# Cross-attention and a routed feed-forward block: the softmax maxima from high parts alone, in products of 64 rows, two at a time

## Chip, cores and metric

The kernel runs on one core of one Trainium2 chip. The metric is the device time of one execution in microseconds, from several runs; the median counts.

## What is computed

Two batches, 512 tokens (latents) of width 128, a context of 154 rows for each. One attention layer with 16 heads of 64 and one feed-forward layer with 16 routed experts and a shared one:

```python
x = x + xattn(ctx, mask, layernorm(x), gm, bm, gl, bl, Wq, Wk, Wv, Wo)
x = x + ffn(layernorm(x), gate_w, gate_bias, w1, w2, w3, ws1, ws2, ws3)

def xattn(features, masks, latents, ...):
    xf, lat = layernorm(features) * gm + bm, layernorm(latents) * gl + bl
    q, kv = lat @ Wq, concatenate([xf, lat])            # 512 queries, 154 + 512 keys
    k, v = kv @ Wk, kv @ Wv                             # 16 heads of 64
    sim = einsum('bhqd,bhfd->bhqf', q * 64 ** -0.5, k)
    sim = sim - stop_gradient(max(sim, axis=-1))
    sim = where(mask, sim, -inf)
    return (softmax(sim) @ v) @ Wo
```

The maximum of a row is taken away ahead of the softmax. It cancels in the quotient: any number near the maximum gives the same result up to rounding.

## The kernel before

**Units.** The attention is done in 16 units: 2 batches by 8 pairs of heads. Within a pair, head 0 has its numbers in rows 0 to 63 of the projections, head 1 in rows 64 to 127. The five engines run the same sequence of units, in loops of two units (buffers with the numbers 0 and 1), and meet at semaphores.

**High and low parts.** Queries and keys are split in a rounded high part (type fp32r, one pass on TensorE) and the rest, the low part. A score is the sum of high x high, low x high and high x low. For that, `QA` holds a head's high part of the queries in rows 0 to 63 and the low part in rows 64 to 127, and `KA` the high part of the keys twice; one product of `KA` and `QA` over 128 rows gives (high + low) x high. `KB` and `QB` (64 rows and two more) hold the low part of the keys, the high part of the queries, and in the two rows the negative maxima of both heads, so that a second product adds the third term and takes the maximum away.

**One unit u on TensorE** (`unit`, L1047). In this order:
1. `project_q` and `project_k` for unit u+1 (L936 to L938), between them `max_rows` (L989): four turns that bring the maxima of unit u into two rows;
2. `weigh_values` of unit u-1 (L1028): probabilities by values, in twelve products for half of the columns each, and `denominators` of unit u-1 (L1037), which wait for the sums of the probabilities on GpSimd (`sum_done`);
3. the eleven score tiles of unit u (`score_tile`, L1011 and L1012, two products of 512 columns each; the first has four), which ACT turns into probabilities (`exp_tile`, L430 to L435). Tile n waits till the exponential of tile n-2 has left its bank;
4. between the score tiles: `project_v` for unit u+1 (L955, L957) behind tile 1, the eight steps of the maxima of unit u+1 (`max_scores`, L981), and `project_out` of unit u-1 (L1043).

Each step of `max_scores` takes 128 queries of one head and gives two products of 336 columns (half of the keys each) over the 128 rows of `KA` and `QA`, into the two banks of psM or psJ in turn. VectorE reduces both banks to one number for each query (`maxima`, L681). Step n waits for the reduction of step n-2, step 1 also for `v_copy` on ACT, which frees psJ.

**The other engines.** ACT, per unit: the rows of the maxima (L442), the high parts of queries (`q_high`, L392) and keys (`k_high`, L400) for each head, the rounded weights (L492), the exponentials, and between the second and the third of them the values (`v_copy`, L417 and L420). VectorE: the low parts (`q_low` L650, `k_low` L659), the quotient of unit u-1 (`norm_out`, L666 to L675), the eight reductions, and the sum into the result (`add_out`, L687). GpSimd: the sums of the probabilities (L331, L336, L341); they start when five exponentials are done. SP issues all transfers in one order (L225 to L266): in `move_parts`, two copies of the high parts of the keys into rows 64 to 127 of `KA` and one of the queries into `QB`. In unit 0 ACT makes these copies itself (`k_copy` L412, `q_copy` L405).

**Behind the attention** comes the feed-forward part: chunks of experts with three products each for two projections (L911 to L913), a small one of 48 rows that spreads the weights of the experts (`spread`, L920), and the product down (L931).

Of the kernel before, what the change touches and what calls it, by code (L numbers as in the profile page):

```python
# [5 lines left out]
F32 = mybir.dt.float32  # L6
F32R = mybir.dt.float32r
# [7 lines left out]
P = 128  # L15
# [31 lines left out]
def build(nc, ctx, xt, xT, cx, mask, maskT, lngb, wqkv, wo, gate_w, gate_b, w1, w3, w2, ws2, ident, sel, own, out):  # L47
# [41 lines left out]
    nm = sb("nm", [P, QT, 2])  # L89

# [7 lines left out]
    rden = sb("rden", [P, S])  # L98
# [3 lines left out]
    w1s = sb("w1s", [P, W13])  # L102
    w3s = sb("w3s", [P, W13])
# [30 lines left out]
    def pb(name, banks):  # L134
# [21 lines left out]
    k_own, q_own, k_moved, den_turned, den_inv = (  # L156
        sem(n) for n in ("k_own", "q_own", "k_moved", "den_turned", "den_inv"))
    q_moved = [sem(f"q_moved{par}") for par in range(2)]
# [40 lines left out]
    def _(sp):  # L199
# [162 lines left out]
    def _(act):  # L362
# [31 lines left out]
        def k_high(u, nb, h):  # L394
            if h == 0:

                act.wait_ge(k_done, u + 1)
            dst = KA[nb][0:DH, h, RW * h:RW * h + KEYS]
            src = psJ[DH * h:DH * h + DH, K_AT + (RW if h == 0 else 0):][:, 0:KEYS]
            nc.scalar.activation(dst, src, ACT.Copy).then_inc(k_hi, 1)  # L400

        def q_copy(u, nb, h):

            act.wait_ge(q_hi, 2 * u + h + 1)
            nc.scalar.activation(QB[nb][0:DH, h, :], QA[nb][0:DH, h, :].bitcast(F32), ACT.Copy).then_inc(q_own, 1)  # L405

        def k_copy(u, nb, h):

            act.wait_ge(k_hi, 2 * u + h + 1)
            dst = KA[nb][DH:P, h, RW * h:RW * h + KEYS]  # L410
            src = KA[nb][0:DH, h, RW * h:RW * h + KEYS]
            nc.scalar.activation(dst, src.bitcast(F32), ACT.Copy).then_inc(k_own, 1)  # L412
# [83 lines left out]
        q_high(0, 0)  # L496
        inputs_high(0)
        k_high(0, 0, 0)
        k_high(0, 0, 1)
        k_copy(0, 0, 0)  # L500
        k_copy(0, 0, 1)
# [3 lines left out]
        q_copy(0, 0, 0)  # L505
        q_copy(0, 0, 1)
# [10 lines left out]
        inputs_high(1)  # L517
        unit(1, 1, 0)
# [50 lines left out]
    def _(dve):  # L569
# [76 lines left out]
        def q_low(u, nb):  # L646
            for h in range(2):

                dve.wait_ge(q_hi, 2 * u + h + 1)
                last = nc.vector.tensor_tensor(QA[nb][DH:P, h, :], psM[DH * h:DH * h + DH, 0:S],  # L650
                                               QA[nb][0:DH, h, :].bitcast(F32), ALU.subtract)
            last.then_inc(q_lo, 1)

        def k_low(u, nb):
            for h in range(2):
                dve.wait_ge(k_hi, 2 * u + h + 1)
                cols = slice(RW * h, RW * h + KEYS)
# [205 lines left out]
    def _(pe):  # L863
# [390 lines left out]
```

## Time and profile before

| | us |
|---|---|
| median of 3 runs (lowest, highest) | 431.91 (431.72, 434.67) |
| the profiled execution: time / span in the trace | 433.32 / 431.6 |
| PE busy (matmuls; modelled ends) | 384.1 |
| PEld busy (weight loads) | 231.6 |
| DVE busy | 273.7 |
| ACT busy | 222.9 |
| POOL busy | 222.0 |

The span runs from the first to the last instruction in the trace; the time of the execution has 1.7 us around it. Busy times of TensorE overlap: matmuls are pipelined, and a weight load runs under the matmul ahead of it. Busy shares are means over the whole span; how the work of the units hangs together is seen only in the timeline and in the chain of waits.

### The profile page before, as it was taken

The page shows a single profiled execution, that of the slowest core. Times are in us where ns is not written, and L with a number is a line of the kernel's source. Part 1 is how long each engine was busy: PE and PEld are TensorE (multiplying, and loading weights), DVE is VectorE, ACT ScalarE, POOL GpSimd, SP SyncE. Part 2 cuts the span into 40 slices and gives each one's busy share as a digit, 9 for nine tenths or more (in the row PEclk, how much of TensorE's full clock was granted, in tenths as well). Part 3 has the DMA queues.
Part 4 walks back from the last instruction along what each step waited for, and adds up shares of the span by engine and source line. Part 5 has one row for each costly group of instructions (what it writes and reads, how often), then busy time and mean ns, then how long its engine had stood idle before and what let it go on. Part 6 is the DMA issues. An engine that isn't in the chain of part 4 may idle for free.

```text
span 431.6 us, 5446 instructions
## 1 busy us (share of the span) xinstructions
PE 384.1 (89%) x1729; PEld 231.6 (54%) x1729; DVE 273.7 (63%) x461; ACT 222.9 (52%) x391; POOL 222.0 (51%) x153
## 2 busy tenths in 40 slices
PE   0779599999999999999999999999999846898897
PEld 0447357465665747474656656474746323354453
DVE  5857856565756758475667566584757385558643
ACT  3667247474745556565747464564646530336121
POOL 4383836573939384755748393937556482000000
PEclk9968799999999999999999999999999986999899
DMA  6503020202022130202020211302020000000000
GB/s 196 144 12 75 2 56 26 62 19 64 26 56 60 25 71 24 58 24 56 26 63 20 62 48 32 74 24 56 13 56 6 1 8 0 0 2 0 24 0 25
DMA packets 14773, 17.25 MB, mean 40 GB/s; under 512 B 2493, under 2 KB 11185, under 8 KB 14755
## 3 DMA queue, kind: packets, MB, share of 16 engines
q1 hardware_dynamic: 14467, 16.96, 16.0%
q8 instruction: 9, 0.15, 0.2%
q10 hardware_dynamic: 288, 0.07, 0.1%
q14 instruction: 9, 0.07, 0.1%
HBM read 7.40 MB, written 0.52 MB: 18 GB/s over the span
## 4 chain that ended last, share of the span: by engine, by line
issue 45%; PE 21%; POOL 20%; DVE 8%; ACT 4%; DMA 1%; POOLq 1%; DVEq 0%
POOL SUM L331 8%; POOL SUM L336 5%; POOL SUM L341 4%; PE psO L1028 2%; POOL wq_lo L315 2%; PE psX L931 2%; PE psT L1011 1%; PE psO L931 1%; PE psM L911 1%; PE psT L920 1%; PE psT L1012 1%; PE psX L1037 1%; DVE nm L681 1%; PE psJ L955 1%; PE psJ L913 1%
## 5 line engine op out<-in xcount | busy, mean ns | idle before, releaser
L341 POOL TENSOR_TENSOR SUM<-SUM,PR 128x1024 f32<-128x1024 f32 x48 | 113.5, 2365 | 5.3 <-ACT PR L435 0.9
L435 ACT ACTIVATE PR<-psT 128x512 f32<-128x512 f32 x128 | 76.1, 597 | 40.8 <-PE psT L1012 40.8
L331 POOL TENSOR_TENSOR SUM<-PR 128x1024 f32<-128x1024 f32 x16 | 38.0, 2372 | 109.4 <-ACT PR L435 109.4
L1011 PE MATMUL psT<-QA,KA 128*128 128x512 f32 x192 | 86.4, 450 | 2.5 <-ACT PR L435 0.2
L1012 PE MATMUL psT<-QB,KB 66*128 66x512 f32 x192 | 77.0, 401 | 0.0
L1028 PE MATMUL psO<-PR,V 128*64 128x512 f32 x320 | 71.4, 592 | 0.0
L681 DVE TENSOR_REDUCE nm<-psM 128x1 f32<-128x672 f32 x64 | 54.8, 857 | 18.3 <-PE psM L981 18.3
L681 DVE TENSOR_REDUCE nm<-psJ 128x1 f32<-128x672 f32 x64 | 54.9, 857 | 9.6 <-PE psJ L981 8.4
L1011 PEld LDWEIGHTS psT<-QA,KA 128*128 128x128 f32 x192 | 36.6, 191 | 26.3 <-issue 15.5
L430 ACT ACTIVATE PRr<-psT,kbias 128x512 f32<-128x512 f32 x16 | 11.0, 688 | 71.4 <-PE psT L1012 71.4
L650 DVE TENSOR_TENSOR QA<-psM,QA 64x512 fp32r<-64x512 f32 x32 | 22.1, 690 | 40.6 <-ACT QA L392 40.4
L1028 PEld LDWEIGHTS psO<-PR,V 128*64 128x64 f32 x320 | 23.0, 137 | 45.8 <-issue 45.8
L336 POOL TENSOR_TENSOR SUM<-SUM,PRr 26x512 f32<-26x512 f32 x32 | 41.0, 1282 | 2.5
L1012 PEld LDWEIGHTS psT<-QB,KB 66*128 66x128 f32 x192 | 36.7, 191 | 5.8 <-issue 3.6
L666 DVE STREAM_TRANSPOSE dturn<-psX 128x512 f32<-128x512 f32 x16 | 11.5, 717 | 43.4 <-PE psX L1037 43.4
L981 PE MATMUL psJ<-KA,QA 128*128 128x336 f32 x128 | 33.2, 341 | 5.5 <-DVE nm L681 5.5
L981 PE MATMUL psM<-KA,QA 128*128 128x336 f32 x128 | 32.2, 333 | 2.6 <-ACT KA L412 1.7
L981 PEld LDWEIGHTS psJ<-KA,QA 128*128 128x128 f32 x128 | 22.7, 195 | 16.0 <-DVE nm L681 7.5
L552 ACT ACTIVATE sil<-psM 128x512 f32<-128x512 f32 (+1 forms) x18 | 10.7, 597 | 34.1 <-PE psJ L913 34.1
L659 DVE TENSOR_TENSOR KB<-psJ,KA 64x672 fp32r<-64x672 f32 x32 | 27.3, 854 | 0.7
L981 PEld LDWEIGHTS psM<-KA,QA 128*128 128x128 f32 x128 | 22.3, 192 | 8.4 <-issue 1.9
L400 ACT ACTIVATE KA<-psJ 64x672 fp32r<-64x672 f32 x32 | 23.2, 726 | 1.3 <-PE psJ L1145 0.5
(195 smaller groups left out, 592.6 us busy)
## 6 DMA issues: line engine op xcount, KB each, us to landing
KA<-KA SPq DMA_DIRECT2D x30, 168.0 KB, 2.5
QB<-QA SPq DMA_DIRECT2D x15, 256.0 KB, 3.3
wqk<-in_wqkv SPq DMA_DIRECT2D x16, 128.0 KB, 2.2
wv<-in_wqkv SPq DMA_DIRECT2D x16, 64.0 KB, 1.8
wop<-in_wo SPq DMA_DIRECT2D x16, 64.0 KB, 1.8
w1s<-in_w SPq DMA_DIRECT2D x1, 544.0 KB, 4.5
w3s<-in_w SPq DMA_DIRECT2D x1, 544.0 KB, 6.1
x_tok<-in_xt SPq DMA_DIRECT2D x2, 256.0 KB, 3.6
```

What stands on the lines that cost most here:

```text
L331: nc.gpsimd.tensor_tensor(s[:, :, :], pr[:, 0], pr[:, 1], ALU.add).then_inc(sum_step, 1)
L336: nc.gpsimd.tensor_tensor(s[r, h, :], s[r, h, :], rest[r, :], ALU.add).then_inc(sum_step, 1)
L341: nc.gpsimd.tensor_tensor(s[:, :, :], s[:, :, :], pr[:, t], ALU.add)\
L400: nc.scalar.activation(dst, src, ACT.Copy).then_inc(k_hi, 1)
L435: last = nc.scalar.activation(PR[par][:, (n - 1) // 2, (n - 1) % 2, :], src, ACT.Exp, scale=SCALE)
L650: last = nc.vector.tensor_tensor(QA[nb][DH:P, h, :], psM[DH * h:DH * h + DH, 0:S], QA[nb][0:DH, h, :].bitcast(F32), ALU.subtract)
L659: last = nc.vector.tensor_tensor(KB[nb][0:DH, h, cols], src, KA[nb][0:DH, h, cols].bitcast(F32), ALU.subtract)
L681: nc.vector.tensor_reduce(nm[:, n % QT, n // QT:n // QT + 1], psMJ[n % 2][:, :, 0:HALF], AX.XY, ALU.max, negate=True).then_inc(max_done, 1)
L981: last = nc.tensor.matmul((psM, psJ)[n % 2][:, 512 * a:512 * a + HALF], QA[par][:, h, P * t:P * t + P], KA[par][:, h, lo:lo + HALF], start ...
L1011: nc.tensor.matmul(dst, KA[par][:, h, lo:lo + P], QA[par][:, h, :], start=j == 0, stop=False)
L1012: last = nc.tensor.matmul(dst, KB[par][:, h, lo:lo + P], QB[par][:, h, :], start=False, stop=j == len(parts) - 1)
L1028: last = nc.tensor.matmul(psO[cols, :], v, p, start=j == 0, stop=j == KT)
```

## The change

The high parts are rounded once for both heads, over 128 rows, into two new buffers `QH` and `KH` (one each, for all units). The maxima are taken from products of `KH` and `QH` alone: step n takes 128 queries and one half of the keys, head 0 in rows 0 to 63 and head 1 in rows 64 to 127, two products of 336 columns over 64 rows each, into two banks. VectorE's reduction gives two numbers (one per head) for each step into `nm2`, and a new one, `join_maxima`, puts the two halves of the keys together behind the last step. `QA`, `KA` and `QB` get their high parts by eight DMA copies per unit from `QH` and `KH`, in unit 0 too; the first score tile of a unit waits for them, and ACT waits for the copies of unit u before it rounds those of unit u+1. `rden` now shares its buffer with `dturn`, `w1s` and `w3s` share one with the probabilities, with a wait for `w13_low` ahead of unit 1.

```diff
+    nm2 = sb("nm2", [P, QT, 2, 2])
+    QH = sb("QH", [P, S], F32R)
+    KH = sb("KH", [P, KC], F32R)
...
-    rden = sb("rden", [P, S])
+    rden = dturn
...
         def move_parts(u):
 
             par = u % 2
+            sp.wait_ge(k_hi, u + 1)
             for h in range(2):
-                cols = slice(RW * h, RW * h + KEYS)
-                sp.wait_ge(k_hi, 2 * u + h + 1)
-                sp.dma_start(KA[par][DH:P, h, cols].bitcast(F32), KA[par][0:DH, h, cols].bitcast(F32)).then_inc(k_moved, 16)
-            sp.wait_ge(q_hi, 2 * u + 2)
-            sp.dma_start(QB[par][0:DH, :, :].bitcast(F32), QA[par][0:DH, :, :].bitcast(F32)).then_inc(q_moved[par], 16)
+                cols, at = slice(RW * h, RW * h + KEYS), RW - RW * h
+                src = KH[DH * h:DH * h + DH, at:at + KEYS].bitcast(F32)
+                for lo in (0, DH):
+                    sp.dma_start(KA[par][lo:lo + DH, h, cols].bitcast(F32), src).then_inc(moved[par], 16)
+            sp.wait_ge(q_hi, u + 1)
+            for h in range(2):
+                src = QH[DH * h:DH * h + DH, :].bitcast(F32)
+                for dst in (QA, QB):
+                    sp.dma_start(dst[par][0:DH, h, :].bitcast(F32), src).then_inc(moved[par], 16)
...
         load_qk(1)
+        move_parts(0)
         load_v(1)
...
-        def q_high(u, nb):
+        def q_high(u):
 
             act.wait_ge(q_done, u + 1)
-            for h in range(2):
-                nc.scalar.activation(QA[nb][0:DH, h, :], psM[DH * h:DH * h + DH, 0:S], ACT.Copy).then_inc(q_hi, 1)
...
+            nc.scalar.activation(QH[:, :], psM[:, 0:S], ACT.Copy).then_inc(q_hi, 1)
+
+        def k_high(u):
+
+            act.wait_ge(k_done, u + 1)
+            nc.scalar.activation(KH[:, :], psJ[:, K_AT:K_AT + KC], ACT.Copy).then_inc(k_hi, 1)
...
             rows(u, par)
-            q_high(u + 1, other)
-            k_high(u + 1, other, 0)
-            k_high(u + 1, other, 1)
+
+            act.wait_ge(moved[par], 64 * (u + 2 - par))
+            q_high(u + 1)
+            k_high(u + 1)
...
-                nc.vector.tensor_reduce(nm[:, n % QT, n // QT:n // QT + 1], psMJ[n % 2][:, :, 0:HALF], AX.XY, ALU.max,
+                nc.vector.tensor_reduce(nm2[:, n // 2, :, n % 2:n % 2 + 1], psMJ[n % 2][:, :, 0:HALF], AX.X, ALU.max,
                                         negate=True).then_inc(max_done, 1)
+
+        def join_maxima(u):
+
+            dve.wait_ge(max_done, (u + 1) * 2 * QT)
+            nc.vector.tensor_reduce(nm[:, :, :], nm2[:, :, :, :], AX.X, ALU.min).then_inc(nm_done, 1)
...
         def max_scores(u, par, n, first=False):
-            h, t = divmod(n, QT)
+            t, a = divmod(n, 2)
             if n == 0:
 
                 pe.wait_ge(q_lo, u + 1)
-                if first:
-                    pe.wait_ge(k_own, 2)
-                else:
-                    pe.wait_ge(k_moved, 32 * u)
+                pe.wait_ge(k_hi, u + 1)
...
-            for a in range(2):
-                lo = RW * h + HALF * a
-                last = nc.tensor.matmul((psM, psJ)[n % 2][:, 512 * a:512 * a + HALF], QA[par][:, h, P * t:P * t + P],
-                                        KA[par][:, h, lo:lo + HALF], start=True, stop=True)
+            for h in range(2):
+                rows, at = slice(DH * h, DH * h + DH), RW - RW * h + HALF * a
+                last = nc.tensor.matmul((psM, psJ)[n % 2][:, 512 * h:512 * h + HALF], QH[rows, P * t:P * t + P],
+                                        KH[rows, at:at + HALF], start=True, stop=True)
             last.then_inc(sm_done, 1)
 
         def max_rows(u):
 
-            pe.wait_ge(max_done, (u + 1) * 2 * QT)
+            pe.wait_ge(nm_done, u + 1)
...
                 pe.wait_ge(rows_out, u + 1)
-                if first:
-                    pe.wait_ge(q_own, 2)
-                else:
-                    pe.wait_ge(q_moved[par], 8 * (u + par))
+                pe.wait_ge(moved[par], 64 * (u + 2 - par))
```

On TensorE the order stays. At the end of a unit, before the change (the last step of the maxima, the last score tile, the next projection of the queries, the turn of the maxima):

```order
L981 MATMUL psJ<-KA,QA 128x336 [waits max_done]
L981 MATMUL psJ<-KA,QA 128x336
L1011 MATMUL psT<-QA,KA 128x512 [waits exp_done]
L1012 MATMUL psT<-QB,KB 128x512
L936 MATMUL psM<-kv_hi,wq_hi 128x512 [waits max_done,wq_low]
L937 MATMUL psM<-kv_lo,wq_hi 128x512
L938 MATMUL psM<-kv_hi,wq_lo 128x512
L989 MATMUL psX<-idf,nm 2x128 [waits max_done]
```

After it, at the same place:

```order
L973 MATMUL psJ<-KH,QH 128x336 [waits max_done]
L973 MATMUL psJ<-KH,QH 128x336
L1000 MATMUL psT<-QA,KA 128x512 [waits exp_done]
L1001 MATMUL psT<-QB,KB 128x512
L931 MATMUL psM<-kv_hi,wq_hi 128x512 [waits max_done,wq_low]
L932 MATMUL psM<-kv_lo,wq_hi 128x512
L933 MATMUL psM<-kv_hi,wq_lo 128x512
L981 MATMUL psX<-idf,nm 2x128 [waits nm_done]
```

Nothing has moved; the two products of the step take `KH` and `QH` (64 rows each, where `KA` and `QA` have 128), and the turn of the maxima waits for `nm_done`.

On VectorE, the end of a unit and the start of the next before (the reductions behind `add_out`, the low parts):

```order
L687 TENSOR_TENSOR acc<-acc,psX 128x512
L681 TENSOR_REDUCE nm<-psJ 128x1
L681 TENSOR_REDUCE nm<-psM 128x1
L681 TENSOR_REDUCE nm<-psJ 128x1
L650 TENSOR_TENSOR QA<-psM,QA 64x512 x2
L659 TENSOR_TENSOR KB<-psJ,KA 64x672 x2
```

and after:

```order
L680 TENSOR_TENSOR acc<-acc,psX 128x512
L669 TENSOR_REDUCE nm<-psJ 128x2
L669 TENSOR_REDUCE nm<-psM 128x2
L669 TENSOR_REDUCE nm<-psJ 128x2
L675 TENSOR_REDUCE nm<-nm 128x8
L639 TENSOR_TENSOR QA<-psM,QH 64x512 x2
L647 TENSOR_TENSOR KB<-psJ,KH 64x672 x2
```

One reduction more stands behind the last step, and each step's reduction gives two numbers.

On SP, the transfers of one unit before (weights of queries and keys, the copies, the weights of the values and of the output):

```order
L231 DMA wqk<-in_wqkv 128x256
L249 DMA KA<-KA 64x672 x2
L251 DMA QB<-QA 64x1024
L236 DMA wv<-in_wqkv 128x128
L241 DMA wop<-in_wo 128x128
```

and after:

```order
L232 DMA wqk<-in_wqkv 128x256
L252 DMA KA<-KH 64x672 x4
L257 DMA QA<-QH 64x512
L257 DMA QB<-QH 64x512
L257 DMA QA<-QH 64x512
L257 DMA QB<-QH 64x512
L237 DMA wv<-in_wqkv 128x128
L242 DMA wop<-in_wo 128x128
```

Eight copies stand where three stood, ahead of the same two loads.

## Rows read from the trace of the kernel before

**Rows 1.** The chain of waits, 197 to 230 us (start us, us, what)
```profile
207.49 2.37 POOL SUM L331
...
227.35 2.37 POOL SUM L331
```

**Rows 2.** Timeline of one unit (start us, us, engine line operation xcount [idle <-releaser])
```profile
200.19 1.08 PE L1037 MATMUL psX<-SUM,ones 128*64 128x512 f32 x4 [0.32 <-POOL SUM L341]
...
205.33 0.57 PE L981 MATMUL psJ<-KA,QA 128*128 128x336 f32 x2
...
206.04 0.19 PEld L1011 LDWEIGHTS psT<-QA,KA 128*128 128x128 f32 x1 [0.42 <-ACT PR L433]
...
206.62 0.47 PE L981 MATMUL psM<-KA,QA 128*128 128x336 f32 x2
...
206.93 0.39 PE L1011 MATMUL psT<-QA,KA 128*128 128x512 f32 x1
...
207.40 0.47 PE L981 MATMUL psJ<-KA,QA 128*128 128x336 f32 x2
207.49 2.37 POOL L331 TENSOR_TENSOR SUM<-PR 128x1024 f32<-128x1024 f32 x1 [6.76 <-ACT PR L435]
...
211.36 0.47 PE L981 MATMUL psJ<-KA,QA 128*128 128x336 f32 x2
...
211.87 0.86 DVE L681 TENSOR_REDUCE nm<-psJ 128x1 f32<-128x672 f32 x1
...
212.85 0.60 PE L989 MATMUL psX<-idf,nm 128*2 128x128 f32 x4
...
215.27 4.46 PE L1028 MATMUL psO<-PR,V 128*64 128x512 f32 x20
...
216.56 1.38 SPq L249 DMA_DIRECT2D KA<-KA  x2
...
220.05 1.08 PE L1037 MATMUL psX<-SUM,ones 128*64 128x512 f32 x4 [0.32 <-POOL SUM L341]
```

**Rows 3.** Timeline, TensorE in unit 1, where it does not wait for POOL
```profile
56.61 4.46 PE L1028 MATMUL psO<-PR,V 128*64 128x512 f32 x20
...
60.90 1.03 PE L1037 MATMUL psX<-SUM,ones 128*64 128x512 f32 x4
```

**Rows 4.** Timeline, TensorE around L920 in the feed-forward part
```profile
373.37 0.50 PE L911 MATMUL psM<-x_hi,w_hi 128*128 128x512 f32 x1
...
373.70 0.40 PE L912 MATMUL psM<-x_lo,w_hi 128*128 128x512 f32 x1
...
378.17 0.40 PE L913 MATMUL psJ<-x_hi,w_lo 128*128 128x512 f32 x1
...
378.49 0.49 PE L920 MATMUL psT<-cparts,sel_r 48*128 48x512 f32 x1
...
378.91 1.12 PE L1043 MATMUL psX<-on,wop 128*128 128x512 f32 x2
```

**Rows 5.** The view of line L920: idle time ahead of it, us and times
```profile
  issue: 6.3, 16
```

**Rows 6.** The view of tile gmx: ns min/median/max, start of the first and last
```profile
L761 DVE TENSOR_REDUCE gmx<-sm_ x2: 220/220/220, 349.8 to 395.7; 128x16 f32<-128x64 f32 x2
```

**Rows 7.** DMA issues (KB each, median us from issue to landing)
```profile
KA<-KA SPq DMA_DIRECT2D x30, 168.0 KB, 2.5
```

**Rows 8.** Timeline of the first maxima
```profile
18.94 1.72 DVE L659 TENSOR_TENSOR KB<-psJ,KA 64x672 fp32r<-64x672 f32 x2
...
21.20 0.55 PE L981 MATMUL psM<-KA,QA 128*128 128x336 f32 x2 [1.70 <-ACT KA L412]
...
21.78 0.86 DVE L681 TENSOR_REDUCE nm<-psM 128x1 f32<-128x672 f32 x1 [1.12 <-PE psM L981]
...
23.59 0.80 POOL L309 TENSOR_SCALAR x_tok<-x_tok,mv,sd 128x128 f32<-128x128 f32 x1 [6.72 <-DVE sd L592]
```

**Rows 9.** Timeline, the denominators in the last unit
```profile
339.42 1.08 PE L1037 MATMUL psX<-SUM,ones 128*64 128x512 f32 x4 [1.02 <-POOL SUM L341]
```

More of the change, by code:

```diff
@@ L101, in build @@
     gbias = sb("gbias", [P, E_N])
-    w1s = sb("w1s", [P, W13])
-    w3s = sb("w3s", [P, W13])
+    w1s, w3s = (PR[1][:, :, :, :].rearrange("p k h s -> p (k h s)")[:, W13 * k:W13 * k + W13] for k in range(2))
     w13_hi = sb("w13_hi", [P, 2, W13], F32R)
@@ L155, in build @@
     sm_done, mrow_done, st_done, pv_done = sem("sm_done"), sem("mrow_done"), sem("st_done"), sem("pv_done")
-    k_own, q_own, k_moved, den_turned, den_inv = (
-        sem(n) for n in ("k_own", "q_own", "k_moved", "den_turned", "den_inv"))
-    q_moved = [sem(f"q_moved{par}") for par in range(2)]
+    den_turned, den_inv, nm_done = (sem(n) for n in ("den_turned", "den_inv", "nm_done"))
+    moved = [sem(f"moved{par}") for par in range(2)]
     den_done, wo_done = sem("den_done"), sem("wo_done")
@@ L386, in _ @@
         last.then_inc(consts_ready, 1)
-        def q_high(u, nb):
+        def q_high(u):
             act.wait_ge(q_done, u + 1)
-            for h in range(2):
-                nc.scalar.activation(QA[nb][0:DH, h, :], psM[DH * h:DH * h + DH, 0:S], ACT.Copy).then_inc(q_hi, 1)
[L394 to L412, printed above, removed]
+            nc.scalar.activation(QH[:, :], psM[:, 0:S], ACT.Copy).then_inc(q_hi, 1)
+        def k_high(u):
+            act.wait_ge(k_done, u + 1)
+            nc.scalar.activation(KH[:, :], psJ[:, K_AT:K_AT + KC], ACT.Copy).then_inc(k_hi, 1)
         def v_copy(u, nb, bank):
@@ L495, in _ @@
         act.wait_ge(pre_pool, PREP_POOL)
-        q_high(0, 0)
+        q_high(0)
         inputs_high(0)
[L498 to L501, printed above, removed]
+        k_high(0)
         deviations(1, 0, QT, 5)
         v_copy(0, 0, psT)
-        q_copy(0, 0, 0)
-        q_copy(0, 0, 1)
         weights_high(1)
@@ L517, in _ @@
         inputs_high(1)
+        act.wait_ge(w13_low, 2)
         unit(1, 1, 0)
@@ L646, in q_low @@
         def q_low(u, nb):
+            dve.wait_ge(q_hi, u + 1)
             for h in range(2):
-                dve.wait_ge(q_hi, 2 * u + h + 1)
-                last = nc.vector.tensor_tensor(QA[nb][DH:P, h, :], psM[DH * h:DH * h + DH, 0:S],
-                                               QA[nb][0:DH, h, :].bitcast(F32), ALU.subtract)
+                rows = slice(DH * h, DH * h + DH)
+                last = nc.vector.tensor_tensor(QA[nb][DH:P, h, :], psM[rows, 0:S], QH[rows, :].bitcast(F32), ALU.subtract)
             last.then_inc(q_lo, 1)
         def k_low(u, nb):
+            dve.wait_ge(k_hi, u + 1)
             for h in range(2):
-                dve.wait_ge(k_hi, 2 * u + h + 1)
-                cols = slice(RW * h, RW * h + KEYS)
-                src = psJ[DH * h:DH * h + DH, K_AT + (RW if h == 0 else 0):][:, 0:KEYS]
-                last = nc.vector.tensor_tensor(KB[nb][0:DH, h, cols], src, KA[nb][0:DH, h, cols].bitcast(F32),
-                                               ALU.subtract)
+                rows, at = slice(DH * h, DH * h + DH), RW - RW * h
+                last = nc.vector.tensor_tensor(KB[nb][0:DH, h, RW * h:RW * h + KEYS], psJ[rows, K_AT + at:K_AT + at + KEYS],
+                                               KH[rows, at:at + KEYS].bitcast(F32), ALU.subtract)
             last.then_inc(k_lo, 1)
@@ L707, in unit @@
             maxima(u + 1, range(5, 2 * QT))
+            join_maxima(u + 1)
         def token_stats(b):
@@ L732, in _ @@
         maxima(0, range(2, 2 * QT))
+        join_maxima(0)
         dve.wait_ge(ld_w, 16)
@@ L990, in max_rows, with score_tile @@
             last.then_inc(mrow_done, 1)
-        def score_tile(u, par, n, first=False):
+        def score_tile(u, par, n):
             bank = (par * STU + n) % 2
@@ L1062, in unit @@
                 denominators(u - 1, other, u + 1)
-            score_tile(u, par, 0, first=not prev)
+            score_tile(u, par, 0)
             if not prev:
```

## The prediction, made before the changed kernel was run

> **What bounds the kernel now.** I read the chain of waits first, then one unit in the timeline, then the two places where TensorE changes the shape of its tiles. The chain repeats, once per unit, the same GpSimd sums: the first sum of one unit starts at 207.49 and that of the next at 227.35, so a unit lasts 19.86 us [rows 1]. It closes through TensorE: the sums end, the denominators L1037 start after a wait of 0.32 us for POOL (200.19 and 220.05), then come score tiles, values, exponentials, and the first sum, which waits for ACT, 6.76 us of idle in all [rows 2]. So POOL is last at L1037. But TensorE is close behind. In unit 1, where it doesn't wait, L1037 starts 60.90 - 56.61 = 4.29 us after the first of the last 20 records of the value products [rows 3]; those start at 215.27 in my unit, so TensorE could have been at L1037 at 219.56 and loses only 220.05 - 219.56 = 0.49 us [rows 2]. That margin decides the case: a change that takes time from TensorE inside the unit gains nothing, and one that adds over 0.49 us is paid 13 times (L1037 of unit 1 to that of unit 14).
>
> **The change, part by part.** *Maximum products.* Each unit has eight steps; in a step TensorE leaves the score tiles, does two products of 336 columns, and comes back. Now a step takes 206.93 - 206.62 = 0.31 us, 0.155 a product [rows 2]. After the change the two products take 64 rows each, in the two halves of the array, with scores over all 128 rows on either side. No row shows such a pair, but one shows the same tile alone: L920, 48 rows, one product of 512 columns, among products over 128 rows. It starts 378.49 - 378.17 = 0.32 us after the product ahead; the next starts 378.91 - 378.49 = 0.42 us later; and the first product after it takes 373.70 - 373.37 = 0.33 us to its successor [rows 4], where products of this size without a change of tile take 0.235 (two score products 207.40 - 206.93 = 0.47) [rows 2]. From the product ahead to the second one behind that is 0.32 + 0.42 + 0.33 = 1.07 us, against 2 x 0.235 without a visit: the visit costs 0.60 us, although its product is one of 0.235. All 16 weight loads of L920 stood behind such an idle time, 6.3 us in all [rows 5]: the load isn't pulled ahead of the running product, going in or coming out. For 336 columns I take off 0.235 - 0.155 = 0.08: 0.52 us. Whether the second product runs beside the first or behind it is open. The nearest row is that of the denominators, which share the array by columns: L1037 is two products in four records and takes 1.08 us [rows 2], L1043, one product over all columns in two records, 1.12 [rows 4]. Two at a time cost no more than one, and I take 0.52 for a visit: 0.52 - 0.31 = 0.21 us more than now. The ends: 0.155 if the change of tile cost nothing (0.155 less than now), and 0.52 + 0.155 = 0.68 if the two ran one behind the other (0.37 more).
>
> The Trainium skill (TensorEngine Tiling, Key Properties) says that changing the tiling mode, not just the tile, drains TensorE, and its table of speedups gives up to 2x for a contraction of 64 or less. The gaps around L920 agree with the first. By the table alone a step would fall to 0.155 us, by the drain it rises to 0.52.
>
> Of the eight visits, the first two lie ahead of the score tile that waits for ACT: its load stands idle 0.42 us, till 206.04, while TensorE had started the second step at 205.33 and was free at 205.64 [rows 2]. So 0.40 us of theirs is covered; 2 x 0.21 = 0.42 is, within 0.02. The other six lie in the open: 6 x 0.21 = 1.26 us. VectorE covers none of it: a step with two score products at 0.235 and a visit takes 0.47 + 0.52 = 0.99 us, longer than its reduction of 0.86 [rows 2].
>
> *Joining the maxima.* A new small reduction on VectorE, from 16 to 8 numbers a row; the nearest is 0.22 us [rows 6]. Behind it waits the turn of the maxima (L989). Now the last reduction runs 0.51 us after its products (211.36, 211.87) and L989 starts at 212.85 [rows 2]. After: 0.45 + 0.86 + 0.04 + 0.22 + 0.12 = 1.69 us from the start of the last products; TensorE itself comes there after 0.34 for the way out (0.42 less the 0.08), 0.33 for the first score product, 0.235 for the second and three projections at 0.235, 1.61. Wait 0.08 us; I take 0.1, with nothing to cover it.
>
> *Rounding over 128 rows.* ACT makes two copies over 128 rows for four over 64. They lie beside the value products, behind which ACT has to wait for L1037 and the first score tile anyway; VectorE starts its low parts behind the first copy as before. Zero. Before the first of the two ACT now waits for the copies by DMA of the unit before, and its eleven exponentials stand queued behind that. Those copies are issued by 222 (below), and ACT's next rounding comes behind L989 of the next unit, at 212.85 + 19.86 = 232.7 [rows 2]: ten us of cover.
>
> *Copies by DMA.* Eight per unit instead of three, 1184 KB instead of 592. SP issues two in 1.38 us from 216.56 [rows 2], so eight end near 222; behind them on SP stands the load of the V weights, which waits for the value projection three score tiles behind L1037 anyway. One lands 2.5 us after its issue [rows 7], so all by about 225, and the next unit's score tiles read them behind L1037 at 220.05 + 19.86 = 239.9: zero, with some 15 us of cover. The maxima no longer wait for them, but that wait wasn't last.
>
> *Start.* The first maxima wait 1.70 us for ACT's copy KA (21.20) and the chain runs on to POOL at 23.59. That copy goes; next late is VectorE's low part of K, which ends at 18.94 + 1.72 = 20.66, before the first reduction (now 21.78) [rows 8]: 1.1 us earlier. Unit 0 gives most of it back: three visits in the open ahead of VectorE's context block and one behind it, 0.84. I keep -0.2. The aliases of buffers and the waits for them meet finished work: zero.
>
> *Sum.* Per unit 1.26 + 0.02 + 0.1 - 0.49 = 0.89 us, times 13 = 11.6. From unit 14 to the last, L1037 waits 1.02 us for POOL [rows 9]: 1.26 + 0.1 - 1.02 = 0.3 more. 11.6 + 0.3 - 0.2 = +11.7 us. The profiled execution took 433.3 us (span 431.6 and 1.7 around it): 445.0. It lies 1.4 above the median of the runs, 431.9; on that scale 443.6, I say 443.5.
>
> **The rivals.**
> - *One behind the other.* The halves don't overlap: 0.37 per visit. Six are 2.22, the first two 0.74 - 0.40 = 0.34: 2.22 + 0.34 + 0.1 - 0.49 = 2.17, times 13 = 28.2, and 1.3 at the end: 431.9 + 29.3 = 461. For it: no row shows two products stacked by rows. Against: the denominators, stacked by columns, do overlap [rows 2, 4].
> - *The change of tile is hidden; not slower.* If the weights of the half tiles were loaded under the running score product, a step would be shorter than now, TensorE would wait longer at L1037, and POOL's 19.86 us would stay: only the start gains, 431.9 - 1.1 = 430.8. It decides once a visit costs under 0.31 + (0.49 - 0.1) / 6 = 0.375 us. For it: TensorE pulls loads ahead everywhere among equal tiles (L981 at 206.62 has no idle time ahead of it [rows 2]). Against: 16 of 16 loads of L920 [rows 5].
> - *The copies come late.* If the eight copies took over 15 us longer than now, the score tiles would wait for the rest, 13 times; at 1 us each 445 without any visit. The three of now leave SP idle for most of the unit: hardly likely.
>
> The Trainium skill (TensorE: Matmul & The Clock Gate, Part 3) says that products in different row groups start about 4 ns apart; by it the first rival falls away and the sum above stands. No row here shows it.
>
> **How the numbers follow.** Forecast 0.67 (437 to 452 for visits of 0.44 to 0.60), one behind the other 0.13, hidden 0.16, copies late 0.02, and 0.02 for a gain that I don't see, since POOL's loop is untouched. A measurement of this kernel tells about 1% from no change, 4.3 us. Of hidden, 0.15 fall within 1% and 0.01 to faster, with the 0.02: 0.03; the other three are slower: 0.82. The range is 432 to 460: it leaves out the better half of the hidden case and the upper half of the first rival.
>
> **What would show it.** Right: a unit of about 20.7 us; idle time marked as issue ahead of the weight loads of both the maxima and the score products behind them; no wait for POOL at L1037; the two maximum products starting together. Wrong in the visit: score products spaced at 0.235 right up to the maxima, and the POOL wait grown to over 1 us. Wrong in the pair: the second product 0.15 us behind the first. Wrong altogether: a wait for a DMA ahead of a unit's first score tile.

## The result, and the profile after

The changed kernel takes 445.08 us (median of 4 runs, 444.11 to 446.57), the kernel before 432.96 us in the runs beside it: the ratio is 1.028, with an interval of 1.024 to 1.032. The change makes the kernel 2.8% slower.

| us, profiled execution | before | after |
|---|---|---|
| time / span in the trace | 433.32 / 431.6 | 446.57 / 443.4 |
| PE busy | 384.1 | 403.8 |
| PEld busy | 231.6 | 212.0 |
| DVE busy | 273.7 | 280.4 |
| ACT busy | 222.9 | 198.3 |
| POOL busy | 222.0 | 222.0 |

ACT got 25 us less to do and POOL the same, and still the time rose; PE's sum rises by 20 us, but a sum does not say where or behind what. The shares of the chain of waits, from the page of the changed kernel, say where the bound now is:

```profile
PE 84%; DVE 8%; issue 3%; ACT 2%; POOL 1%; DMA 1%; DVEq 0%; ACTq 0%
```

POOL's sums, which closed the chain of every unit before [rows 1], have left it. The timeline shows a unit from its denominators (L1026, before L1037) to the next ones:

```profile
205.47 1.03 PE L1026 MATMUL psX<-SUM,ones 128*64 128x512 f32 x4
...
212.73 2.37 POOL L338 TENSOR_TENSOR SUM<-PR 128x1024 f32<-128x1024 f32 x1 [7.69 <-ACT PR L426]
...
226.28 1.03 PE L1026 MATMUL psX<-SUM,ones 128*64 128x512 f32 x4
```

The unit lasts 226.28 - 205.47 = 20.81 us, against 19.86 [rows 2]. Neither L1026 has a wait for POOL behind it in brackets, where L1037 had 0.32 us. POOL's first sum now waits 7.69 us for ACT, before 6.76: the idle time has moved from TensorE to POOL. The view of line L1026 says the same of all units, since its only entry of idle time is TensorE's own:

```profile
  issue: 8.9, 30
```

Two steps of the maxima, the third and the fourth of this unit, in the timeline:

```profile
211.95 0.19 PEld L973 LDWEIGHTS psM<-KH,QH 64*128 64x128 f32 x2 [0.37 <-issue]
211.95 0.42 PE L973 MATMUL psM<-KH,QH 64*128 64x336 f32 x2
...
212.30 0.19 PEld L1000 LDWEIGHTS psT<-QA,KA 128*128 128x128 f32 x1 [0.17 <-issue]
212.30 0.50 PE L1000 MATMUL psT<-QA,KA 128*128 128x512 f32 x1
...
212.64 0.40 PE L1001 MATMUL psT<-QB,KB 66*128 66x512 f32 x1
...
212.97 0.42 PE L973 MATMUL psJ<-KH,QH 64*128 64x336 f32 x2
```

From one step to the next it is 212.97 - 211.95 = 1.02 us, where it was 207.40 - 206.62 = 0.78 [rows 2]: 0.24 more. The reader can see how: the loads of both sides stand behind idle time marked as issue, 0.37 us going in and 0.17 coming out. The products start 212.97 - 212.64 = 0.33 us behind the score product ahead, the next score product 212.30 - 211.95 = 0.35 us behind them, and that one takes 212.64 - 212.30 = 0.34 to its successor, where a score product between its like takes 0.235. The two products of a step run beside each other: their records together last 0.42 us, and a single one lasts as long, as the view of line L973 shows:

```profile
L973 PE MATMUL psM<-KH,QH x128: 415/419/645, 18.9 to 341.7; 64*128 64x336 f32 x128
...
  issue: 32.8, 89
  DVE nm L669: 13.9, 13
  ACT VR L411: 5.5, 15
```

Most of the idle time ahead of L973 is no wait for another engine: 32.8 us in 89 places are "issue", the way into the other tile. The row "ACT VR L411: 5.5, 15" is the second step of each unit, where TensorE waits for ACT anyway:

```profile
210.88 0.19 PEld L973 LDWEIGHTS psJ<-KH,QH 64*128 64x128 f32 x2 [0.38 <-ACT VR L411]
...
211.28 0.19 PEld L1000 LDWEIGHTS psT<-QA,KA 128*128 128x128 f32 x1 [0.21 <-ACT PR L424]
```

The joining reduction and what waits for it, at the end of the same unit's maxima:

```profile
217.91 0.42 PE L973 MATMUL psJ<-KH,QH 64*128 64x336 f32 x2
...
219.26 0.17 DVE L675 TENSOR_REDUCE nm<-nm 128x8 f32<-128x16 f32 x1
219.31 0.40 PE L933 MATMUL psM<-kv_hi,wq_lo 128*128 128x512 f32 x1
...
219.58 0.60 PE L981 MATMUL psX<-idf,nm 128*2 128x128 f32 x4
```

The turn of the maxima starts 219.58 - 219.31 = 0.27 us behind the last projection, where 0.235 is the spacing without a wait: the join costs 0.04 us here. The copies by DMA (KB each, median us from issue to landing) take 0.4 to 0.6 us longer than the two of the keys before [rows 7]; the third one of before, QB<-QA with 256 KB, took 3.3 us. The view of line L1000 shows no score tile that waits for one:

```profile
KA<-KH SPq DMA_DIRECT2D x64, 168.0 KB, 2.9
QA<-QH SPq DMA_DIRECT2D x32, 128.0 KB, 3.1
```

The 443.4 - 431.6 = 11.8 us of span can be split by the starts of the denominators (those of units 1 to 15): up to unit 1 the changed kernel is 0.98 us earlier (59.92 for 60.90 [rows 3]); the thirteen units to 330.25 take 270.33 us for 258.51, 11.82 more, 0.91 each; the last unit takes 350.29 - 330.25 = 20.04 for 339.42 - 319.41 = 20.01, 0.03 more; and behind it lie 93.11 us for 92.18, 0.93 more. Sum: 11.80. The time of this execution has 3.2 us around its span, that of before 1.7; the medians differ by 12.1.

### The profile page after: what moved, and what is told of

Same layout as the page of the kernel before. It is cut to its first block, busy times and chain, and to the rows that moved or that the text cites. A ratio compares the mean times of both kernels' runs of the same rounds, so it can differ in the third digit from the quotient of the medians.

```text
span 443.4 us, 5524 instructions
## 1 busy us (share of the span) xinstructions
PE 403.8 (91%) x1729; PEld 212.0 (48%) x1729; DVE 280.4 (63%) x477; ACT 198.3 (45%) x355; POOL 222.0 (50%) x153
## 4 chain that ended last, share of the span: by engine, by line
PE 84%; DVE 8%; issue 3%; ACT 2%; POOL 1%; DMA 1%; DVEq 0%; ACTq 0%
PE psO L1017 19%; PE psT L1000 15%; PE psT L1001 10%; PE psJ L973 5%; PE psM L973 5%; PE psJ L950 4%; PE psX L1032 4%; PE psX L1026 3%; PE psX L926 2%; PE psX L981 2%; PE psO L926 1%; PE psM L906 1%; PE psJ L931 1%; PE psJ L932 1%; PE psT L915 1%
## 5 line engine op out<-in xcount | busy, mean ns | idle before, releaser
L1000 PE MATMUL psT<-QA,KA 128*128 128x512 f32 x192 | 96.2, 501 | 0.4 <-ACT PR L426 0.2
L669 DVE TENSOR_REDUCE nm<-psM 128x2 f32<-128x672 f32 x64 | 54.8, 857 | 20.9 <-PE psM L973 20.8
L669 DVE TENSOR_REDUCE nm<-psJ 128x2 f32<-128x672 f32 x64 | 54.9, 857 | 15.9 <-PE psJ L973 14.1
L1000 PEld LDWEIGHTS psT<-QA,KA 128*128 128x128 f32 x192 | 36.4, 190 | 38.5 <-issue 27.2
L639 DVE TENSOR_TENSOR QA<-psM,QH 64x512 fp32r<-64x512 f32 x32 | 22.1, 690 | 41.5 <-ACT QH L398 41.3
L973 PE MATMUL psJ<-KH,QH 64*128 64x336 f32 x128 | 27.6, 427 | 6.3 <-DVE nm L669 4.8
L973 PE MATMUL psM<-KH,QH 64*128 64x336 f32 x128 | 27.2, 422 | 1.1 <-DVE nm L669 1.0
L647 DVE TENSOR_TENSOR KB<-psJ,KH 64x672 fp32r<-64x672 f32 x32 | 27.3, 854 | 0.7
L973 PEld LDWEIGHTS psJ<-KH,QH 64*128 64x128 f32 x128 | 12.2, 188 | 29.4 <-issue 16.2
L433 ACT ACTIVATE QB<-psX 2x512 fp32r<-2x512 f32 x32 | 17.0, 578 | 15.9 <-PE psX L981 15.9
L906 PE MATMUL psM<-x_hi,w_hi 128*128 128x512 f32 (+1 forms) x18 | 13.1, 728 | 10.8 <-issue 9.3
```

The costliest lines, as they stand in the source:

```text
L639: last = nc.vector.tensor_tensor(QA[nb][DH:P, h, :], psM[rows, 0:S], QH[rows, :].bitcast(F32), ALU.subtract)
L647: last = nc.vector.tensor_tensor(KB[nb][0:DH, h, RW * h:RW * h + KEYS], psJ[rows, K_AT + at:K_AT + at + KEYS], KH[rows, at:at + KEYS].bitc ...
L669: nc.vector.tensor_reduce(nm2[:, n // 2, :, n % 2:n % 2 + 1], psMJ[n % 2][:, :, 0:HALF], AX.X, ALU.max, negate=True).then_inc(max_done, 1)
L973: last = nc.tensor.matmul((psM, psJ)[n % 2][:, 512 * h:512 * h + HALF], QH[rows, P * t:P * t + P], KH[rows, at:at + HALF], start=True, sto ...
L1000: nc.tensor.matmul(dst, KA[par][:, h, lo:lo + P], QA[par][:, h, :], start=j == 0, stop=False)
```

## The experiments

"The unit" in this table is the mean from the second to the fourteenth of these starts in the profiled execution (12 units).

| run | what it is | median us | ratio to before (interval) | unit us |
|---|---|---|---|---|
| before | | 431.9 to 433.7 | 1 | 19.87 |
| after | | 445.08 | 1.028 (1.024 to 1.032) | 20.80 |
| e1_full_rows | after, products over 128 rows | 433.72 | 1.001 (0.999 to 1.003) | 19.87 |
| e2_half_alone | before, products of 64 rows, one behind the other | 461.47 | 1.063 (1.058 to 1.067) | 21.89 |
| e3_split_after | after, first sum split | 444.71 | 1.025 (1.022 to 1.028) | 20.80 |
| e4_full_split | e1 and split sum | 426.40 | 0.984 (0.981 to 0.987) | 19.56 |
| e5_before_split | before and split sum | 423.53 | 0.977 (0.975 to 0.979) | 19.32 |
| e6_copies_twice | after, each copy twice | 444.88 | 1.027 (1.024 to 1.029) | 20.80 |
| e7_join_twice | after, joined twice | 447.55 | 1.031 (1.029 to 1.034) | 20.96 |
| e8_first_two_half | e4, steps 1 and 2 in halves | 425.52 | 0.981 (0.978 to 0.983) | 19.55 |
| e9_middle_two_half | e4, steps 4 and 5 in halves | 431.68 | 0.995 (0.993 to 0.997) | 20.03 |
| e10_full_no_join | e4, no join | 422.91 | 0.975 (0.973 to 0.978) | 19.28 |

**Is it the tile of the products?** e1_full_rows keeps all of the change but the tile and the one rounding of the queries, which is done head by head again. The queries' high parts go into a buffer with zeros in the other head's rows, so that a product over all 128 rows gives one head's scores (the product alone is shown; the buffer, its zeros and the waits go with it):

```diff
-                last = nc.tensor.matmul((psM, psJ)[n % 2][:, 512 * h:512 * h + HALF], QH[rows, P * t:P * t + P],
-                                        KH[rows, at:at + HALF], start=True, stop=True)
+                last = nc.tensor.matmul((psM, psJ)[n % 2][:, 512 * h:512 * h + HALF], QZ[:, h, P * t:P * t + P],
+                                        KH[:, at:at + HALF], start=True, stop=True)
```

> The changed kernel in all but one thing: the queries of each head are rounded into a buffer of their own whose other 64 rows are zero, so that each maximum product runs over all 128 rows, without a change of tile, and gives the same maxima. Join, copies by DMA, new buffers and waits stay. Change of tile is the cost: a step of the maxima falls from 1.02 to 0.78 us, the unit from 20.81 to POOL's 19.86, L1037's counterpart waits for POOL again, and the time is 430 to 433 us, that of the kernel before less up to 1 us of the start. Rival, the cost lies in the join, the copies or the new buffers: 443 to 446.

It takes 433.72 us, no different from before and a little over what was expected, with a step of 0.78 us and a unit of 19.87: without the products of 64 rows the loss is gone. In the profiled execution 1.29 us are gained up to unit 1 (59.61 for 60.90) and 1.33 lost again behind the last denominators (93.51 us for 92.18). The rounding of the keys, copies, join and the other waits together change nothing that can be measured, in a kernel that waits for POOL; what they cost TensorE, up to what it has to spare, is hidden here.

**What a visit costs without the second half.** e2_half_alone takes the kernel before and uses rows 0 to 63 of its buffers alone, for both products. Its maxima come from high parts alone too.

```diff
-                last = nc.tensor.matmul((psM, psJ)[n % 2][:, 512 * a:512 * a + HALF], QA[par][:, h, P * t:P * t + P],
-                                        KA[par][:, h, lo:lo + HALF], start=True, stop=True)
+                last = nc.tensor.matmul((psM, psJ)[n % 2][:, 512 * a:512 * a + HALF], QA[par][0:DH, h, P * t:P * t + P],
+                                        KA[par][0:DH, h, lo:lo + HALF], start=True, stop=True)
```

> The kernel before with one thing of the change: the maximum products take the high parts alone, rows 0 to 63 of both buffers, so both of a step run in the same half of the array, one behind the other. No join, no new copies. Change of tile is the cost: a step has the visit of the changed kernel (1.02 us) and one product more in a row (0.155), 1.18 us; the unit goes from 19.86 to about 21.9 and the time to about 458 (454 to 462). Rival, the cost lies in the join, the copies or the new buffers: 431 to 434. Second rival, half tiles run at half rate: over 465.

461.47 us, the slowest of all. A step in its timeline:

```profile
220.20 0.56 PE L981 MATMUL psM<-KA,QA 64*128 64x336 f32 x2
...
220.69 0.50 PE L1011 MATMUL psT<-QA,KA 128*128 128x512 f32 x1
...
221.03 0.39 PE L1012 MATMUL psT<-QB,KB 66*128 66x512 f32 x1
...
221.35 0.57 PE L981 MATMUL psJ<-KA,QA 64*128 64x336 f32 x2
```

Way in (0.32) and first score product (0.34) are those of the changed kernel; the way out is 220.69 - 220.20 = 0.49 for 0.35. So the pair in two halves saves 0.14 us, nearly the time of one product of 336 columns (0.155 in rows 2). A visit with nothing saved costs 0.24 + 0.14 = 0.38 us more than two products over all rows: that is the change of tile.

**Which loop set the time?** Three kernels get the same edit: POOL's first sum, over both heads behind the fifth exponential, becomes two sums of one head each.

```diff
-            step = u * 5
+            step = u * 6
...
-            pool.wait_ge(exp_done, u * STU + 5)
-            nc.gpsimd.tensor_tensor(s[:, :, :], pr[:, 0], pr[:, 1], ALU.add).then_inc(sum_step, 1)
+            for h in range(2):
+                pool.wait_ge(exp_done, u * STU + 4 + h)
+                nc.gpsimd.tensor_tensor(s[:, h, :], pr[:, 0, h, :], pr[:, 1, h, :], ALU.add).then_inc(sum_step, 1)
...
```

In the changed kernel (e3_split_after):

> The changed kernel, with POOL's first sum of a unit split by head, so that its first half starts one exponential (some 0.9 us) earlier. TensorE is last at the denominators of the changed kernel: unit 20.81 as before the split, time 444 to 446, only POOL's sums end earlier. Rival, POOL's loop still sets the unit: 0.85 us less per unit, 13 times, 434.

With products over all rows (e4_full_split):

> The products over 128 rows with zeros (no change of tile) and POOL's first sum split by head. Here POOL is last at the denominators, by 0.49 us over what TensorE needs by itself: the unit falls from 19.86 to about 19.4, 13 times 0.45 = 5.9 us, and the last unit, where POOL is 1.02 us late, gives 0.8 more: 424 to 426 us, faster than the kernel before by 1.5%. Rival, TensorE was not that close and POOL hides more: 420. Rival, TensorE is already last: 431.

In the kernel before (e5_before_split):

> The kernel before with one edit: GpSimd adds the two halves of the first sum of the denominators head by head, each behind its own exponentials, in place of both heads in one instruction behind the later ones. No product and no copy changes. Theory (the unit before is set by GpSimd's sums, with TensorE close behind): the unit falls from 19.86 us to what TensorE needs, about 19.4 us, thirteen times 0.45 = 5.9 and some 0.8 less in the end, so 425 to 427 us. The run with products over all 128 rows and the same split gave 19.56 us, of which some 0.25 may be the joining reduction on the path, which this kernel does not have, so 424 is possible. Rival (the wait for the sums is no limit, TensorE is): the time stays at 432.

The changed kernel doesn't notice it (unit 20.80 both times): TensorE sets its unit. The kernel before falls to 19.32 us a unit and 423.53 us: it was POOL that set 19.87, and TensorE had 19.87 - 19.32 = 0.55 us to spare. What is left is TensorE's own: idle time ahead of the denominators that ends with POOL falls from 5.6 us in 14 places to 0.2 us in one. e4 gains less than e5 and came out a little above what was expected, with a unit of 19.56. The 0.24 us between the two were put down to the join, and that was tried next.

**The join.** e10_full_no_join is e4 with the two halves of one head's keys in a step, as before, so that nothing is left to join (VectorE's reduction over both halves and the wait for it are as before again):

```diff
-            t, a = divmod(n, 2)
+            h, t = divmod(n, QT)
...
-            for h in range(2):
+            for a in range(2):
...
-            join_maxima(u + 1)
```

> The version with products over all 128 rows and the split sum (426.4 us, unit 19.57), but with the pairs as the kernel before had them: the two halves of one head's keys, one reduction over both, no joining reduction. Maxima still come from the high parts alone, and the eight copies by DMA stay. Theory (the 0.25 us by which that unit is longer than the one of the kernel before with the split sum, 19.32, is the joining reduction): unit 19.3 to 19.35, 423 us (422 to 424). Rival (it is the earlier maxima, the rounding or the copies): unit 19.57, 426.4.

The unit is 19.28 us: the join is what e4 pays for. Its place in e4, and the same place in e10:

```profile
208.19 0.40 PE L937 MATMUL psM<-kv_hi,wq_lo 128*128 128x512 f32 x1
208.36 0.17 DVE L679 TENSOR_REDUCE nm<-nm 128x8 f32<-128x16 f32 x1
...
208.68 0.60 PE L985 MATMUL psX<-idf,nm 128*2 128x128 f32 x4
```

```profile
206.52 0.40 PE L930 MATMUL psM<-kv_hi,wq_lo 128*128 128x512 f32 x1
206.75 0.60 PE L978 MATMUL psX<-idf,nm 128*2 128x128 f32 x4
```

0.49 us from the last projection to the turn, against 0.23. In the changed kernel that spacing was 0.27: with its way out of the last visit TensorE comes from the last products to the last projection in 219.31 - 217.91 = 1.40 us, in e4 in 1.23 (206.96 to 208.19). e7_join_twice takes this cover away from the other side: the changed kernel, with the reduction done twice, one behind the other.

```diff
...
+            nc.vector.tensor_reduce(nm3[:, :, :], nm2[:, :, :, :], AX.X, ALU.min).then_inc(nm_half, 1)
+            dve.wait_ge(nm_half, u + 1)
             nc.vector.tensor_reduce(nm[:, :, :], nm2[:, :, :, :], AX.X, ALU.min).then_inc(nm_done, 1)
```

> The changed kernel with the reduction that joins the maxima done twice, one behind the other (the first result is not used). Theory A (the join lies on the path between the last maxima and TensorE's transposes, with under 0.05 us to spare): each of the fourteen units gets longer by one reduction of 0.17 us and the gap behind it, 0.2 in all, so 445 + 14 x 0.2 = 447.8 us (447 to 449). Theory B (the join is covered by the projection of the next queries): no change, 444 to 446.

```profile
220.35 0.17 DVE L676 TENSOR_REDUCE nm<-nm 128x8 f32<-128x16 f32 x1
220.39 0.40 PE L936 MATMUL psM<-kv_hi,wq_lo 128*128 128x512 f32 x1
220.55 0.17 DVE L678 TENSOR_REDUCE nm<-nm 128x8 f32<-128x16 f32 x1
...
220.87 0.60 PE L984 MATMUL psX<-idf,nm 128*2 128x128 f32 x4
```

The spacing grows from 0.27 to 0.48, the unit by 0.16 where 0.2 was expected, the time by 2.5 us (447.55). Theory A holds: the join stood on the edge in the changed kernel, and most of what is added to it is paid.

**Which visits count?** Two kernels made from e4 take two of the eight steps over 64 rows, the rest over 128 (`n < 2` in e8, `3 <= n < 5` in e9):

```diff
-                at = RW - RW * h + HALF * a
-                last = nc.tensor.matmul((psM, psJ)[n % 2][:, 512 * h:512 * h + HALF], QZ[:, h, P * t:P * t + P],
-                                        KH[:, at:at + HALF], start=True, stop=True)
+                at, rows = RW - RW * h + HALF * a, slice(DH * h, DH * h + DH) if n < 2 else slice(0, P)
+                last = nc.tensor.matmul((psM, psJ)[n % 2][:, 512 * h:512 * h + HALF], QZ[rows, h, P * t:P * t + P],
+                                        KH[rows, at:at + HALF], start=True, stop=True)
```

> The version with products over all 128 rows and the split sum (426.4 us, unit 19.56), but with the first two of a unit's eight pairs of maxima products in halves of the rows, as in the change; the other six stay over all rows. Theory (the first two visits lie where TensorE waits for ScalarE anyway): unit 19.55 to 19.65, 426 to 428 us. Rival (each visit costs its 0.24 us wherever it stands): 2 x 0.24 x 13 = 6.2, so 432 to 433 us.

> The same version, but with the fourth and the fifth pair of maxima products in halves of the rows, which stand where TensorE waits for nobody; the other six stay over all rows. Theory (a visit in the open costs 0.21 to 0.24 us): unit 19.98 to 20.04, 13 x 0.42 to 0.48 = 5.5 to 6.2, so 432 to 433 us. Rival (the price belongs to the whole row of eight, or GpSimd or the exponentials take it up): below 428 us.

The first two are free (unit 19.55 for 19.56, 425.52 us for 426.40). The two in the middle cost 20.03 - 19.56 = 0.47 us a unit, 0.23 each. The timeline of e9 has both kinds next to each other:

```profile
204.66 0.39 PE L1005 MATMUL psT<-QB,KB 66*128 66x512 f32 x1
204.89 0.47 PE L977 MATMUL psM<-KH,QZ 128*128 128x336 f32 x2
...
205.43 0.40 PE L1005 MATMUL psT<-QB,KB 66*128 66x512 f32 x1
205.76 0.42 PE L977 MATMUL psJ<-KH,QZ 64*128 64x336 f32 x2
...
206.46 0.39 PE L1005 MATMUL psT<-QB,KB 66*128 66x512 f32 x1
```

Over 128 rows it is 205.43 - 204.66 = 0.77 us from one L1005 to the next, over 64 rows 206.46 - 205.43 = 1.03. The median of e9, 431.68, lies just under the 432 expected.

**The copies.** e6_copies_twice makes each of the eight copies once more, into buffers that nobody reads, and counts both in the waits.

```diff
...
                     sp.dma_start(KA[par][lo:lo + DH, h, cols].bitcast(F32), src).then_inc(moved[par], 16)
+                    sp.dma_start(KX[lo:lo + DH, h, :], src).then_inc(moved[par], 16)
...
```

> The changed kernel with each of the eight copies of a unit made once more by DMA, into buffers that nobody reads; the waits count both. Theory (the copies land some ten us before anyone needs them): no change, 445 us within 1, unit 20.80. Rival (the copies, or SP's time to issue them, are part of the longer unit): at least another 0.3 us in each unit, 449 or more.

444.88 us and a unit of 20.80: twice the traffic changes nothing.

## Why the prediction was right, and where it missed

The forecast was 443.5 us and slower; 445.08 was measured. Direction, cause and size of a unit came out: 0.89 us more a unit predicted, 0.91 measured. Inside that number four terms missed by a little and offset each other, and the terms outside the units missed by more. That the time came within 1.6 us is in part luck: the start and the last unit together cost 1.05 us less than forecast, and 0.93 us behind the attention, which nobody forecast, made up for most of that.

- **POOL bounds it, TensorE 0.49 us behind.** e5 and e3 show it from both sides. The slack was 0.55, not 0.49. From the value products to the denominators e5 takes 213.51 - 209.22 = 4.29 us, as read from unit 1 [rows 3]; but the wait also makes the denominators longer, 1.01 us to the first score product (200.19 to 201.20) for 0.96 in e5 (194.21 to 195.17), and those 0.05 were not in the reading.
- **A visit costs 0.21 more.** 0.24 in the changed kernel, 0.23 in e9. Way in 0.33 (taken 0.32), way out 0.35 (0.34), first score product 0.34 (0.33): each of the three pieces read off L920 [rows 4] was 0.01 short. For six open visits 1.44, not 1.26.
- **The first two are covered.** Within 0.02 predicted, nothing measured (e8).
- **The pair runs together.** Shown by the records and by e2, which loses 0.14 us more in each visit. The rival's arithmetic held as well: without its join its unit is 2.17 - 0.1 = 2.07 us longer, and that of e2 is 21.89 - 19.87 = 2.02. That it was priced at 461 and e2 measured 461.47 is closer than that, and in part chance (behind the last denominators the profiled execution of e2 takes 94.65 us, that of before 92.18). The changed kernel isn't that case.
- **The join costs 0.1.** 0.04. The working (1.69 us against 1.61) was of the right kind: 1.67 against 1.64. That the price is one of cover, not of the reduction, shows in the 0.26 that e4 pays for the same instruction.
- **Rounding and copies cost nothing.** e6 shows it for the copies; e1 shows for the rounding of the keys that it costs less than the slack. The one rounding of the queries was not tried alone.

Per unit then 6 x 0.24 + 0.04 - 0.55 = 0.93, against 0.91 to 0.93 by the starts (the first of the thirteen steps included or not).

- **The start, -0.2, was mis-sized: -0.98.** The gain at the first reduction is 1.01 us (20.77 for 21.78 [rows 8]), where 1.1 was worked out. 0.90 of it is left where TensorE goes on behind its long wait for VectorE (49.19 for 50.09), and 0.08 more comes behind that. (At unit 1 e1_full_rows is another 0.31 earlier, 59.61: up to 53.56 the two are level, and from 53.90 on its products have the spacing of the higher clock, 0.21 us for 448 columns, where those of the changed kernel still have 0.37.) The step that failed is the give-back of 0.84: unit 0's visits cost nothing up to there. In the changed kernel the last score product ahead of the wait starts 1.00 us later than in e1_full_rows (44.84 for 43.84), and the wait is shorter by as much:

```profile
49.19 0.65 PE L973 MATMUL psJ<-KH,QH 64*128 64x336 f32 x2 [3.95 <-DVE nm L669]
...
50.78 0.63 PE L931 MATMUL psM<-kv_hi,wq_hi 128*128 128x512 f32 x1
```

```profile
49.21 0.93 PE L976 MATMUL psJ<-KH,QZ 128*128 128x336 f32 x2 [4.97 <-DVE nm L672]
...
50.79 0.63 PE L934 MATMUL psM<-kv_hi,wq_hi 128*128 128x512 f32 x1
```

Both start within 0.02 us of each other. The three visits ahead of VectorE's context block do reach VectorE, as the prediction had it: its last reduction ahead of the block starts 0.52 us later (42.35 for 41.83). But the block makes up for it in one instruction, L597 (in e1_full_rows L600), which takes 0.87 us for 1.42:

```profile
42.35 0.86 DVE L669 TENSOR_REDUCE nm<-psM 128x2 f32<-128x672 f32 x1 [0.16 <-PE psM L973]
43.09 2.75 POOL L343 TENSOR_TENSOR SUM<-SUM,PRr 26x512 f32<-26x512 f32 x2
...
43.60 0.87 DVE L597 TENSOR_SCALAR lat<-lat,kvT 128x160 f32<-128x160 f32 x1
44.38 0.31 DVE L598 TENSOR_TENSOR kvT<-kvT,valid 128x160 f32<-128x160 f32 x1
```

```profile
41.83 0.86 DVE L672 TENSOR_REDUCE nm<-psM 128x2 f32<-128x672 f32 x1
...
43.08 1.42 DVE L600 TENSOR_SCALAR lat<-lat,kvT 128x160 f32<-128x160 f32 x1
43.11 2.74 POOL L344 TENSOR_TENSOR SUM<-SUM,PRr 26x512 f32<-26x512 f32 x2
44.42 0.31 DVE L601 TENSOR_TENSOR kvT<-kvT,valid 128x160 f32<-128x160 f32 x1
```

In both, VectorE's next instruction starts (44.38, 44.42) right where the first of GpSimd's two sums of 1.28 us ends (43.09 + 1.28 = 44.37, 43.11 + 1.28 = 44.39), and in the kernel before too (45.30; 44.00 + 1.28 = 45.28). So it looks as if VectorE had to wait there for GpSimd, visits or not; no run was made to show it. The visit that stands behind the wait costs nothing on its way out either: 1.59 and 1.58 us to the projection (the last section says why that is not free).

- **The last unit, +0.3, was mis-sized: +0.03.** From the denominators to the last score product it takes 13.13 us (330.25 to 343.38) for 11.72 (319.41 to 331.13), 1.41 longer, where 1.26 was taken. Behind it stands the turn of the sums (L861, before L866), which waits for the last maxima: that wait, which the prediction left out, falls from 0.48 to 0.28 us and gives 0.2 back, where 0.1 was added for the join. From the value products to the denominators it takes 4.29 us (346.00 to 350.29) for 5.48 (333.94 to 339.42), so 1.19 goes with the wait for POOL, not the 1.02 in brackets [rows 9]. 1.41 - 0.2 - 1.19 = 0.02 is left.
- **Behind the attention, nothing predicted: +0.93.** The runs don't tie it to the change: e3_split_after, which has all of the change, takes 92.13 us there, before 92.18; see below.

The Trainium skill (TensorEngine Tiling (Array Packing), Key Properties) says that a change of the tiling mode drains TensorE. The trace agrees: 89 loads of L973 behind 32.8 us of issue idle. By its table (Overview, Theoretical Speedup) of up to 2x for a contraction of 64 or less alone the step would have got shorter. e2 against the changed kernel shows that the gain by the pair is there, 0.14 us, and that the way in and out, 0.38 us, takes it back more than twice.

The Trainium skill (TensorE: Matmul & The Clock Gate, Part 3) says that products in different row groups start about 4 ns apart. Two records that last 0.42 us together and 0.419 us singly agree with that.

## What to carry to other kernels

Half tiles don't pay one pair at a time between products over all rows: each visit here costs 0.24 us more than the two full products that it replaces, unless TensorE waits for somebody at that place. Several pairs in a row, with one way in and one way out, should come out better, since each pair saves 0.14 us; no run here tried it. Look for the loop that sets the unit before touching TensorE: a single split of POOL's first sum gives 2.3% (ratio 0.977, interval 0.975 to 0.979), while the change to the maxima over full rows gives nothing by itself (1.001). Of the change, maxima from high parts without half tiles and without the join can stay beside the split (e10, ratio 0.975 with an interval of 0.973 to 0.978): e5 and e10 both beat either kernel of this case, and whether e10 is faster than e5 these runs don't tell.

## What the hardware showed that was not expected

**At the lower clock the pair pays for its way out.** In the two stretches at 49.2 us above TensorE is at the lower of its two levels (a granted clock of 0.50 is 1.2 GHz, 1.00 is 2.4); products of 512 columns are 0.43 us apart (50.78 to 51.21) instead of 0.235. From the maxima through two score products to the projection it takes 1.59 us over 64 rows and 1.58 over 128. That doesn't make the way out free. e2_half_alone has the same place with both products in one half, at a granted clock of 0.50 too:

```profile
49.82 0.93 PE L981 MATMUL psJ<-KA,QA 64*128 64x336 f32 x2 [3.22 <-DVE nm L681]
...
51.70 0.63 PE L936 MATMUL psM<-kv_hi,wq_hi 128*128 128x512 f32 x1
```

That is 1.88 us: the pair saves 1.88 - 1.59 = 0.29, and the change of tile costs 1.88 - 1.58 = 0.30. At the higher clock the same path costs 0.35 + 0.34 = 0.69 us in the changed kernel, 0.49 + 0.34 = 0.83 in e2 and 0.31 + 0.235 = 0.545 over 128 rows [rows 2]: the pair saves 0.14, and the change of tile costs 0.83 - 0.545 = 0.285. So what the pair saves doubles with the slower clock, and the price of the way out, in microseconds, hardly changes. The lower clock is seen at one place in one unit, and there all three kernels come out of a wait for VectorE; no run was made for it.

**The clock behind a pause of TensorE comes back at different moments.** Ahead of the feed-forward part TensorE is idle for 9.3 us in both kernels and starts again at the lower level. Four windows, of before and of after, over the 8 us that follow; the columns are the length, the busy time of PE, PEld, DVE, ACT and POOL, the granted clock, and DMA:

```profile
359.42:363.42 4.00, 3.81 (x10) 2.28 (x12) 2.88 (x15) 0.00 (x0) 0.00 (x0) 0.57 0.00 0
363.42:367.42 4.00, 4.00 (x22) 1.26 (x18) 0.00 (x0) 0.00 (x0) 0.00 (x0) 1.00 0.00 0
```

```profile
370.29:374.29 4.00, 3.89 (x10) 2.27 (x12) 2.80 (x15) 0.00 (x0) 0.00 (x0) 0.50 0.00 0
374.29:378.29 4.00, 4.00 (x20) 1.25 (x18) 0.00 (x0) 0.00 (x0) 0.00 (x0) 0.86 0.00 0
```

The same products from the end of the pause to L887 (after: L882) take 367.92 - 359.61 = 8.31 us before and 379.59 - 370.40 = 9.19 after. That is 0.88 of the 0.93 us. Over all twelve kernels the part behind the denominators of unit 15 lasts from 89.46 us (e9) to 94.65 (e2), though no edit touches TensorE's products in it and the denominators there don't wait for the split sum; that is worth remembering when one execution is set against another, and why the units were read from the starts within the attention and the times from medians.
